# x kept as two halves on 128 partitions and the support matmuls alternating between two row tiles, in a decayed graph aggregation with layer norm

## Chip, cores and metric

The kernel runs on one core of a Trainium2 chip. The metric is the device time of one execution in microseconds (us). Before the change the median of three runs is 741.53 us (741.42 to 742.67).

## What is computed

`x` is 8192 x 64, `adj` an 8192 x 8192 matrix of zeros and ones in float32 (256 MB), `weight` 64 x 64, `bias` 64.

```
support = input @ weight
mask = (adj != 0).astype(support.dtype)
rank = jnp.cumsum(mask, axis=1)
deg = rank[:, -1:]
k = jnp.minimum(deg, float(MAX_NEIGH))          # MAX_NEIGH = 100
pos = rank - (deg - k)
w = mask * jnp.where(pos > 0, DECAY ** (k - pos), 0.0)   # DECAY = 0.5
out = w @ support + bias
return _layernorm(x + out, axis=-1)
```

The last neighbour of a row weighs 1, the one before it a half, and so on.

## The kernel before

The adjacency matrix is laid out as 8 slabs of 1024 rows; each slab is worked through in 64 blocks of 128 columns of `adj`, from the last block to the first. A block is a 128 x 1024 tile. Sixteen blocks are a pass, four a group, and one DMA of SyncE (SP) brings a group (2 MB) into one of the four slots of `adj_ring` (L161). A slab is two chains of 512 rows (`CHAINS`), each with its own PSUM banks `count` and `acc`.

**Main loop.** Per block VectorE (DVE) turns the 0/1 numbers into a bf16 `mask` (L333), of which there are sixteen buffers. Per block and chain TensorE (PE) does three matmuls of 512 columns: the rest of the count (L492), the next count (L453), and the weighted sum into `acc` with the block's `support` (L501). ScalarE (ACT) makes weights out of the counts (L262). SP refills a slot of the ring when its four blocks have been compared (it waits on `mask_ready`, L161). Behind each slab ACT scales `acc` and adds the bias (L272), DVE adds x (L355; for the last slab L423 straight from PSUM), PE turns the rows (L473), and DVE and GpSimd (POOL) do the layer norm. After the last slab that chain stands alone.

**Preamble.** Before the main loop can run, `support` must be there, in fp16 as an upper and a lower part, scaled by a power of two that depends on the largest absolute value of all of `support`:

- SP issues `weight` (L157), all of x transposed (L158, 64 x 8192 fp32, 2 MB, on partitions 0 to 63), then the first four groups of the adjacency matrix (L161) and the bias (L185).
- PE waits for `weight` and x and then does 64 fp32 matmuls (L439), one for each block of 128 rows of x: the stationary operand is 64 x 128 of x, the moving one the 64 x 64 weight matrix. Eight blocks fill one PSUM bank; there are `PREPS` = 8 banks (`prep_bank`), filled one after the other. Each bank's last matmul adds 1 to `sup_summed`. In the profile one such matmul is two pairs of a weight load (PEld) and a matmul.
- DVE takes the largest value of each bank as it comes (L294). In the same queue it also compares the first four groups, one group after bank 1, 3, 5 and 6 (counted from 0; L296 to L298, L328), each behind the wait for that group's load. Behind bank 7 it takes the largest of the eight (L300).
- PE turns that column (L445), DVE makes the two scales out of it (L302 to L313), PE spreads them (L447), ACT and DVE write the upper and the lower part of `support` (L252, L322), and PE starts the main loop (L463, L453) when four banks' lower parts are there (L461).

The order of the work on every engine is that of the code; semaphores alone tie the engines together.

```
if s in (1, 3, 5, PREPS - 2):
    compare_group(s // 2 if s % 2 else RING - 1)
```

Of the kernel before, what the change touches and what calls it, by code (L numbers as in the profile page):

```python
# [21 lines left out]
def bass_decayed_graph_layernorm(nc, x_columns, adj_blocks, weight, bias, out):  # L22
# [7 lines left out]
    fp32, bf16, fp16 = mybir.dt.float32, mybir.dt.bfloat16, mybir.dt.float16  # L30
    u16, i32 = mybir.dt.uint16, mybir.dt.int32
    ALU = mybir.AluOpType
# [3 lines left out]
    P = 128  # L36
    D, N = x_columns.shape
    BLOCKS = N // P
    SLABS, GROUPS, _, GROUP, ROWS = adj_blocks.shape
    CHAINS = 2  # L40
    RUN = ROWS // CHAINS
# [18 lines left out]
    PREP = RUN // D  # L60
    PREPS = BLOCKS // PREP
# [5 lines left out]
    with ExitStack() as ctx:  # L67
        def sb(name, shape, dt):
            return ctx.enter_context(nc.sbuf_tensor(name, shape, dt))
# [7 lines left out]
        adj_ring = [sb(f"adj_ring{r}", [P, GROUP, ROWS], fp32) for r in range(RING)]  # L77
        mask = [sb(f"mask{i}", [P, ROWS], bf16) for i in range(MASKS)]
        wts = [[sb(f"wts{c}_{i}", [P, RUN], bf16) for i in range(2)] for c in range(CHAINS)]
        x_cols = sb("x_cols", [D, N], fp32)  # L80
        w_sb = sb("w_sb", [D, D], fp32)
        sup_last = sb("sup_last", [P, PREP * D], fp32)
        largest = sb("largest", [P, PREPS], fp32)
        largest_row = sb("largest_row", [P, 1], fp32)
# [1 line left out]
        scales = sb("scales", [P, 2], fp32)  # L86
# [8 lines left out]
        bias_sb = sb("bias_sb", [P, 1], fp32)  # L95
        y = sb("y", [P, TILES, D], fp32)
        sums = [sb(f"sums{c}", [P, RUN], fp32) for c in range(CHAINS)]
# [8 lines left out]
        acc = [pb(f"acc{c}", [P, RUN], fp32) for c in range(CHAINS)]  # L106
        spare = [pb(f"spare{b}", [P, RUN], fp32) for b in range(8 - 2 * CHAINS)]
        prep_bank = count + acc + spare
        rows_turned = spare[:CHAINS]
        turned, spread_scales = count[0][0:1, 0:P], count[0][:, P:P + 2]  # L110

        def of_step(s, part):
            first = BLOCKS - (s + 1) * PREP
            return support[:, first:first + PREP, part, :]

        def upper(s):
# [8 lines left out]
        consts_made = sem("consts_made")  # L125
# [28 lines left out]

        @block.sync
        def _(sp):
            sp.dma_start(w_sb[:, :], weight).then_inc(w_loaded, 16)  # L157
            sp.dma_start(x_cols[:, :], x_columns).then_inc(cols_loaded, 16)  # L158

            def load(r, slab, group):  # L160
                return sp.dma_start(adj_ring[r][:, :, :],  # L161
# [20 lines left out]

            for r in range(RING):
                load(r, 0, r)
            sp.dma_start(bias_sb[D:P, :], bias.rearrange("(d a) -> d a", a=1))\  # L185
              .then_inc(bias_loaded, 16)
            with sp.Fori(1, PASSES) as q:
                load_pass(0, q)
# [13 lines left out]
        def _(pool):  # L202
# [17 lines left out]
                               fill=-1.0 - OWN, base=0, pattern=[[-1, P]], channel_multiplier=1)\  # L220
                .then_inc(consts_made, 1)
            pool.memset(ones_f[:, :], 1.0).then_inc(consts_made, 1)
            pool.memset(bias_sb[0:D, :], 0.0).then_inc(consts_made, 1)
            pool.memset(ident[:, :], 0.0).then_inc(const_steps, 1)
            pool.memset(minus_half[:, :], -0.5).then_inc(const_steps, 1)
            pool.wait_ge(const_steps, 6)
# [19 lines left out]
        def _(act):  # L246
# [18 lines left out]
            def copy_sums(slab, of=slice(0, P)):  # L265

                for c in range(CHAINS):
                    act.wait_ge(summed[c], slab + 1)
                    if not isinstance(slab, int) or slab > 0:

                        act.wait_ge(turns_made[c], slab)
                    act.activation(sums[c][of, :], acc[c][of, :], ACT.Identity, bias=bias_sb[of, 0:1],  # L272
                                   scale=scales[of, 1:2]).then_inc(sums_copied[c], 1)
# [6 lines left out]
                make_weights(slab)  # L280
                copy_sums(slab)
            make_weights(SLABS - 1)
            copy_sums(SLABS - 1, of=slice(D, P))


        @block.vector
        def _(dve):
# [61 lines left out]
                    if normed:  # L349
                        norm_step(norm_of, k)  # L350

            def add_x(slab, c):

                dve.wait_ge(sums_copied[c], slab + 1)
                dve.tensor_tensor(sums[c][0:D, :], sums[c][0:D, :],  # L355
                                  x_cols[:, bass.ds(slab * ROWS + c * RUN, RUN)], ALU.add)\
                   .then_inc(norm_steps, 1)

            def norm_waits(slab, number):
# [40 lines left out]
            with dve.Fori(1, PASSES) as q:  # L400
                compare_pass(0, q)

            def next_slab(slab, by_blocks=False):


                compare_pass(slab, 0)
                for c in range(CHAINS):
                    add_x(slab - 1, c)
                compare_pass(slab, 1)
                compare_pass(slab, NORM_AT, norm_of=slab - 1, by_blocks=by_blocks)  # L410
                with dve.Fori(NORM_AT + 1, PASSES) as q:
                    compare_pass(slab, q, by_blocks=by_blocks)

            next_slab(1)
            with dve.Fori(2, SLABS - 1) as slab:
                next_slab(slab)
            next_slab(SLABS - 1, by_blocks=True)
            for c in range(CHAINS):

                dve.wait_ge(summed[c], SLABS)  # L420
                dve.wait_ge(turns_made[c], SLABS - 1)
                first = (SLABS - 1) * ROWS + c * RUN
                dve.scalar_tensor_tensor(out=sums[c][0:D, :], in0=acc[c][0:D, :], scalar=scales[0:D, 1:2],  # L423
                                         in1=x_cols[:, first:first + RUN], op0=ALU.mult, op1=ALU.add)\
                   .then_inc(norm_steps, 1)
            for number in range(CHAINS + 1, NORM_STEPS + 1):
                norm_waits(SLABS - 1, number)
# [3 lines left out]
        @block.tensor  # L431
        def _(pe):
            mm = nc.tensor.matmul
            pe.wait_ge(w_loaded, 16)
            pe.wait_ge(cols_loaded, 16)
            for s in range(PREPS):
                for t in range(PREP):
                    tile = BLOCKS - (s + 1) * PREP + t
                    last = mm(prep_bank[s][:, t * D:(t + 1) * D], x_cols[:, tile * P:(tile + 1) * P],  # L439
                              w_sb[:, :], start=True, stop=True)  # L440
                last.then_inc(sup_summed, 1)
            pe.wait_ge(ones_made, 3)
            pe.wait_ge(consts_made, 5)
            pe.wait_ge(largest_found, 1)
# [114 lines left out]
```

## Time and profile before

| | |
|---|---|
| runs | 741.53 us median (741.42, 741.53, 742.67) |
| profiled execution, first to last instruction | 740.1 us, that is 1.4 us under the median; what lies around its span is not listed for it apart |
| PE busy | 703.8 us (95%) |
| ACT busy | 627.2 us (85%) |
| DVE busy | 407.1 us (55%) |
| DMA, mean over the span | 369 GB/s, engines over 90% busy in most slices |
| x transfer, issue to landing | 13.0 us |
| first support matmul | 14.71 us from the span's start |
| first matmul of the main loop | 49.35 us |

Busy time says where an engine works, not what the end waits for. The profile is read in stretches: the preamble up to 49.35 us, where DVE and ACT are mostly idle, and the main loop behind it.

### The profile page before, as it was taken

How to read it: one execution, taken by the hardware profiler on the slowest of the kernel's cores; microseconds unless marked ns; L12 is line 12 of the kernel's file. 1: busy time of each engine (PE TensorE's matmuls, PEld its weight loads, DVE VectorE, ACT ScalarE, POOL GpSimd, SP SyncE). 2: the span in 40 equal slices, each digit the busy share in tenths (PEclk: the TensorE clock that was granted, in tenths of full speed). 3: DMA queues.
4: the chain of work that ended last, by engine and by line, in shares of the span. 5: the costliest groups of instructions: out<-in, count | busy, mean ns of one | idle time of the engine just before them, and what ended most of it. 6: DMA issues, size and time to landing. Idle time of an engine off the chain costs nothing.

```text
span 740.1 us, 10773 instructions
## 1 busy us (share of the span) xinstructions
PE 703.8 (95%) x3227; PEld 288.4 (39%) x3291; DVE 407.1 (55%) x718; ACT 627.2 (85%) x1050; POOL 24.7 (3%) x33
## 2 busy tenths in 40 slices
PE   2969999999999999999999999999999999999995
PEld 2943333343333433343333433343333433334331
DVE  0565555556555655557555655557555565557523
ACT  0049999989999899989999899988999899998994
POOL 1000000001000100001000010001000010001001
PEclk9999999999999999999999999999999999999998
DMA  8987999999999999999999999999999999999500
GB/s 228 429 366 300 383 413 415 385 380 389 428 406 386 373 413 426 389 376 406 413 417 368 388 396 428 406 378 364 428 426 383 381 395 421 407 395 410 240 0 14
DMA packets 22844, 272.80 MB, mean 369 GB/s; under 512 B 2736, under 2 KB 2736, under 8 KB 7408
## 3 DMA queue, kind: packets, MB, share of 16 engines
q1 hardware_dynamic: 22272, 270.82, 91.7%
q0 software_dynamic: 560, 1.84, 0.6%
q8 instruction: 6, 0.10, 0.0%
q14 instruction: 6, 0.05, 0.0%
HBM read 270.55 MB, written 2.10 MB: 368 GB/s over the span
## 4 chain that ended last, share of the span: by engine, by line
issue 96%; POOL 3%; DVE 1%; POOLq 0%; DVEq 0%
POOL inv L231 2%; DVE result L394 1%; DVE mask L333 0%; POOLq L238 0%; POOL zeros L203 0%; POOL out L235 0%; POOLq L235 0%; POOL ones L204 0%; POOLq L231 0%; DVEq L368 0%; POOL after L210 0%; POOL after L216 0%; POOL rest L213 0%; POOL rest L219 0%; POOLq L234 0%
## 5 line engine op out<-in xcount | busy, mean ns | idle before, releaser
L262 ACT ACTIVATE wts<-count 128x512 uint16<-128x512 f32 x1024 | 610.6, 597 | 60.4 <-PE count L453 10.5
L333 DVE TENSOR_SCALAR mask<-adj_ring 128x1024 bf16<-128x1024 f32 x512 | 353.3, 693 | 279.2 <-PE count L492 259.4
L501 PE MATMUL acc<-wts,support 128*128 128x512 bf16 x1022 | 383.4, 378 | 3.3 <-ACT wts L262 2.1
L453 PE MATMUL count<-mask,after 128*128 128x512 bf16 x1000 | 380.0, 380 | 5.3 <-DVE support L322 4.2
L492 PE MATMUL count<-mask,rest 128*128 128x512 bf16 x986 | 374.4, 380 | 1.8 <-ACT wts L262 0.4
L492 PEld LDWEIGHTS count<-mask,rest 128*128 128x128 bf16 x1008 | 96.7, 96 | 313.3 <-ACT wts L262 310.8
L501 PEld LDWEIGHTS acc<-wts,support 128*128 128x128 f16 (+1 forms) x1032 | 100.4, 98 | 97.0 <-ACT wts L262 7.0
L453 PEld LDWEIGHTS count<-mask,after 128*128 128x128 bf16 x1024 | 99.2, 97 | 3.4 <-issue 0.6
L231 POOL TENSOR_TENSOR inv<-var,minus_half 128x8 f32<-128x8 f32 x8 | 16.6, 2072 | 695.9 <-DVE var L389 695.9
L252 ACT ACTIVATE support<-sup_last,scales 128x512 f16<-128x512 f32 x1 | 0.7, 722 | 26.4 <-DVE scales L317 26.4
L439 PE MATMUL count<-w_sb,x_cols 64*128 64x64 f32 x32 | 7.1, 418 | 14.7 <-DMA x_cols<-in_x_columns 14.7
L249 ACT ACTIVATE sup_last<-count 128x512 f32<-128x512 f32 x1 | 0.6, 597 | 16.2 <-PE count L439 16.2
L439 PE MATMUL spare<-w_sb,x_cols 64*128 64x64 f32 x64 | 13.9, 417 | 0.0
L439 PEld LDWEIGHTS spare<-w_sb,x_cols 64*128 64x128 f32 x64 | 13.8, 330 | 0.0
L439 PEld LDWEIGHTS count<-w_sb,x_cols 64*128 64x128 f32 x32 | 6.9, 329 | 14.7 <-issue 14.7
L423 DVE SCALAR_TENSOR_TENSOR sums<-acc,scales,x_cols 64x512 f32<-64x512 f32 x2 | 1.4, 739 | 19.3 <-PE acc L501 19.3
L272 ACT ACTIVATE sums<-acc,bias_sb,scales 128x512 f32<-128x512 f32 (+1 forms) x16 | 11.5, 774 | 0.0
L294 DVE TENSOR_REDUCE largest<-sup_last 128x1 f32<-128x512 f32 x1 | 0.7, 686 | 19.1 <-ACT sup_last L249 19.1
L379 DVE TENSOR_REDUCE y<-spare 128x256 f32<-128x512 f32 x16 | 10.9, 684 | 0.4 <-PE spare L473 0.4
L473 PE MATMUL spare<-ident,sums 128*128 128x128 f32 x64 | 9.7, 273 | 0.5 <-ACT sums L272 0.5
L473 PEld LDWEIGHTS spare<-ident,sums 128*128 128x128 f32 x64 | 7.9, 141 | 3.7 <-DVE sums L423 0.7
L355 DVE TENSOR_TENSOR sums<-sums,x_cols 64x512 f32<-64x512 f32 x14 | 8.9, 676 | 0.0
(51 smaller groups left out, 80.6 us busy)
## 6 DMA issues: line engine op xcount, KB each, us to landing
adj_ring<-in_adj_blocks SPq DMA_DIRECT2D x120, 2048.0 KB, 9.7
adj_ring<-in_adj_blocks SPq DMA_DIRECT2D x32, 512.0 KB, 7.5
x_cols<-in_x_columns SPq DMA_DIRECT2D x1, 2048.0 KB, 13.0
out<-result POOLq DMA_DIRECT2D x7, 256.0 KB, 7.5
out<-result SPq DMA_DIRECT2D x1, 256.0 KB, 2.0
w_sb<-in_weight SPq DMA_DIRECT2D x1, 16.0 KB, 1.9
bias_sb<-in_bias SPq DMA_DIRECT2D x1, 0.2 KB, 31.4
```

The costliest lines, as they stand in the source:

```text
L231: pool.tensor_tensor(inv[:, :], var[:, :], minus_half[:, :], ALU.pow).then_inc(inverted, 1)
L262: act.activation(wts[c][k % 2][:, :].bitcast(u16), count[c][:, :], ACT.Relu, scale=128.0).then_inc(wts_ready[c], 1)
L272: act.activation(sums[c][of, :], acc[c][of, :], ACT.Identity, bias=bias_sb[of, 0:1], scale=scales[of, 1:2]).then_inc(sums_copied[c], 1)
L333: dve.tensor_scalar(mask[k % MASKS][:, :], adj_ring[k // GROUP][:, k % GROUP, :], 0.0, None, ALU.not_equal).then_inc(mask_ready, 1)
L355: dve.tensor_tensor(sums[c][0:D, :], sums[c][0:D, :], x_cols[:, bass.ds(slab * ROWS + c * RUN, RUN)], ALU.add)\
L379: now = dve.tensor_reduce(y[:, c * RUN_TILES:(c + 1) * RUN_TILES, :], rows_turned[c][:, :].rearrange("p (t s d) -> p t d s", s=PARTS, d=D) ...
L394: now = tt(result[:, :, :], y[:, :, :], spread(inv), ALU.mult)
L439: last = mm(prep_bank[s][:, t * D:(t + 1) * D], x_cols[:, tile * P:(tile + 1) * P], w_sb[:, :], start=True, stop=True)
L453: mm(count[c][:, :], after[:, :], mask[k % MASKS][:, c * RUN:(c + 1) * RUN], start=False, stop=True, skip_group_check=True).then_inc(count ...
L473: turn = nc.tensor.transpose(rows_turned[c][:, t * P:(t + 1) * P], sums[c][:, t * P:(t + 1) * P], ident[:, :])
L492: count_rest = mm(count[c][:, :], rest[:, :], mask[k % MASKS][:, rows], start=False, stop=True, skip_group_check=True)
L501: add = mm(acc[c][:, rows], support[:, bass.ds(blk, 1), :, :].rearrange("p b s d -> p (b s d)"), wts[c][k % 2][:, rows], start=False, stop ...
```

## The change

x is held on 128 partitions: rows 0 to 4095 (as columns) on partitions 0 to 63, rows 4096 to 8191 on partitions 64 to 127, brought by two DMAs of 64 partitions and 16 KB per partition; the weight matrix is loaded twice, once for each half. The support matmuls go over two banks at a time, and alternate between a block of the second half (partitions 64 to 127) and one of the first (partitions 0 to 63). Even banks hold the second half of the blocks, odd banks the first half (`first_of`). `sup_summed` goes up by 2 behind each two banks. The bias goes to partitions 0 to 63 of `bias_sb` and the zeros to 64 to 127; ACT and DVE swap partition halves in the last slab's end, and `add_x` reads the half of x in which the slab lies, so DVE's loop over slabs becomes two loops. POOL gets two waits around the memset of `bias_sb`.

```diff
-        x_cols = sb("x_cols", [D, N], fp32)
-        w_sb = sb("w_sb", [D, D], fp32)
+        x_cols = sb("x_cols", [P, N // 2], fp32)
+        w_sb = sb("w_sb", [P, D], fp32)
...
+        def first_of(s):
+
+            return (BLOCKS if s % 2 == 0 else BLOCKS // 2) - (s // 2 + 1) * PREP
+
         def of_step(s, part):
-            first = BLOCKS - (s + 1) * PREP
+            first = first_of(s)
...
-            sp.dma_start(w_sb[:, :], weight).then_inc(w_loaded, 16)
-            sp.dma_start(x_cols[:, :], x_columns).then_inc(cols_loaded, 16)
+            for h in range(2):
+                sp.dma_start(w_sb[h * D:(h + 1) * D, :], weight).then_inc(w_loaded, 16)
+            for h in range(2):
+                sp.dma_start(x_cols[h * D:(h + 1) * D, :], x_columns[:, h * N // 2:(h + 1) * N // 2])\
+                  .then_inc(cols_loaded, 16)
...
-            sp.dma_start(bias_sb[D:P, :], bias.rearrange("(d a) -> d a", a=1))\
+            sp.dma_start(bias_sb[0:D, :], bias.rearrange("(d a) -> d a", a=1))\
...
-            pool.memset(bias_sb[0:D, :], 0.0).then_inc(consts_made, 1)
+            pool.wait_ge(consts_made, 3)
+            pool.memset(bias_sb[D:P, :], 0.0).then_inc(consts_made, 1)
+            pool.wait_ge(consts_made, 4)
...
-            copy_sums(SLABS - 1, of=slice(D, P))
+            copy_sums(SLABS - 1, of=slice(0, D))
...
-            def add_x(slab, c):
+            def add_x(slab, c, upper):
 
                 dve.wait_ge(sums_copied[c], slab + 1)
-                dve.tensor_tensor(sums[c][0:D, :], sums[c][0:D, :],
-                                  x_cols[:, bass.ds(slab * ROWS + c * RUN, RUN)], ALU.add)\
+                of = slice(D, P) if upper else slice(0, D)
+                first = (slab - SLABS // 2 if upper else slab) * ROWS + c * RUN
+                dve.tensor_tensor(sums[c][of, :], sums[c][of, :], x_cols[of, bass.ds(first, RUN)], ALU.add)\
                    .then_inc(norm_steps, 1)
...
-            next_slab(1)
-            with dve.Fori(2, SLABS - 1) as slab:
-                next_slab(slab)
-            next_slab(SLABS - 1, by_blocks=True)
+            next_slab(1, False)
+            with dve.Fori(2, SLABS // 2 + 1) as slab:
+                next_slab(slab, False)
+            with dve.Fori(SLABS // 2 + 1, SLABS - 1) as slab:
+                next_slab(slab, True)
+            next_slab(SLABS - 1, True, by_blocks=True)
...
-                dve.scalar_tensor_tensor(out=sums[c][0:D, :], in0=acc[c][0:D, :], scalar=scales[0:D, 1:2],
-                                         in1=x_cols[:, first:first + RUN], op0=ALU.mult, op1=ALU.add)\
+                dve.scalar_tensor_tensor(out=sums[c][D:P, :], in0=acc[c][D:P, :], scalar=scales[D:P, 1:2],
+                                         in1=x_cols[D:P, first:first + RUN], op0=ALU.mult, op1=ALU.add)\
...
-            pe.wait_ge(w_loaded, 16)
-            pe.wait_ge(cols_loaded, 16)
-            for s in range(PREPS):
+            pe.wait_ge(w_loaded, 32)
+            pe.wait_ge(cols_loaded, 32)
+            for s in range(0, PREPS, 2):
+
                 for t in range(PREP):
-                    tile = BLOCKS - (s + 1) * PREP + t
-                    last = mm(prep_bank[s][:, t * D:(t + 1) * D], x_cols[:, tile * P:(tile + 1) * P],
-                              w_sb[:, :], start=True, stop=True)
-                last.then_inc(sup_summed, 1)
+                    for h in (1, 0):
+                        col = (first_of(s + 1 - h) + t) * P - h * N // 2
+                        last = mm(prep_bank[s + 1 - h][:, t * D:(t + 1) * D],
+                                  x_cols[h * D:(h + 1) * D, col:col + P], w_sb[h * D:(h + 1) * D, :],
+                                  start=True, stop=True)
+                last.then_inc(sup_summed, 2)
```

PE's queue in the preamble before, with the banks' numbers: each bank is filled by itself.

```order
0 L431 UNCONDITIONAL_BRANCH [waits barrier_Pool_Activation_PE_DVE_SP_release]
1 L439 MATMUL count0<-w_sb,x_cols 128x64 [waits cols_loaded,w_loaded]
2 L439 MATMUL count0<-w_sb,x_cols 128x64 x7
3 L439 MATMUL count1<-w_sb,x_cols 128x64 x8
4 L439 MATMUL acc0<-w_sb,x_cols 128x64 x8
5 L439 MATMUL acc1<-w_sb,x_cols 128x64 x8
```

The same place of the changed kernel: the matmuls go to two banks in turn (`count0` takes blocks of the second half, `count1` of the first), so the banks 0 and 1 are full at the same time, then 2 and 3, and so on.

```order
0 L443 UNCONDITIONAL_BRANCH [waits barrier_Pool_Activation_PE_DVE_SP_release]
1 L453 MATMUL count0<-w_sb,x_cols 128x64 [waits cols_loaded,w_loaded]
2 L453 MATMUL count1<-w_sb,x_cols 128x64
3 L453 MATMUL count0<-w_sb,x_cols 128x64
4 L453 MATMUL count1<-w_sb,x_cols 128x64
5 L453 MATMUL count0<-w_sb,x_cols 128x64
```

SP's queue at the start of the changed kernel:

```order
1 L162 DMA w_sb<-in_weight 64x64 x2
2 L164 DMA x_cols<-in_x_columns 64x4096 x2
3 L168 DMA adj_ring<-in_adj_blocks 128x4096 x4
4 L192 DMA bias_sb<-in_bias 64x1
```

Two issues are new, one of the weight and one of x, and all four adjacency loads stand behind both.

DVE's queue between the banks 4 and 7 of the changed kernel (the names of the banks are `spare`, the two reductions of the first row those of banks 4 and 5):

```order
8 L303 TENSOR_REDUCE largest<-spare 128x1 [waits sup_summed] x2
9 L342 TENSOR_SCALAR mask<-adj_ring 128x1024 [waits adj_loaded2]
10 L342 TENSOR_SCALAR mask<-adj_ring 128x1024 x3
11 L303 TENSOR_REDUCE largest<-spare 128x1 [waits sup_summed]
12 L342 TENSOR_SCALAR mask<-adj_ring 128x1024 [waits adj_loaded3]
13 L342 TENSOR_SCALAR mask<-adj_ring 128x1024 x3
14 L303 TENSOR_REDUCE largest<-spare 128x1 [waits sup_summed]
```

This order is the same as before; the reduction of bank 7 stands behind the compares of the fourth group, and those behind its load and behind the reduction of bank 6.

## Rows read from the trace of the kernel before

**Rows 1.** The profile's page: span, busy time of the engines, DMA in 40 slices.
```profile
span 740.1 us, 10773 instructions
PE 703.8 (95%) x3227; PEld 288.4 (39%) x3291; DVE 407.1 (55%) x718; ACT 627.2 (85%) x1050; POOL 24.7 (3%) x33
DMA  8987999999999999999999999999999999999500
```
**Rows 2.** Waits, whole span: who waited for whom, total us, times, longest.
```profile
DVE mask L333 <- PE count L492: 259.4, 426, 2.2
ACT wts L262 <- PE count L453: 10.5, 24, 1.4
```
**Rows 3.** Timeline of the preamble, SP and PE: start, duration, instruction, count.
```profile
0.94 0.58 SPq L157 DMA_DIRECT2D w_sb<-in_weight  x1
1.57 0.58 SPq L158 DMA_DIRECT2D x_cols<-in_x_columns  x1
2.20 2.20 SPq L161 DMA_DIRECT2D adj_ring<-in_adj_blocks  x4
14.71 7.06 PE L439 MATMUL count<-w_sb,x_cols 64*128 64x64 f32 x32 [14.71 <-DMA x_cols<-in_x_columns]
21.57 7.03 PE L439 MATMUL acc<-w_sb,x_cols 64*128 64x64 f32 x32
28.40 13.86 PE L439 MATMUL spare<-w_sb,x_cols 64*128 64x64 f32 x64
```
**Rows 4.** The same timeline, DVE, from bank 5 to the end of its reductions.
```profile
36.07 2.49 DVE L333 TENSOR_SCALAR mask<-adj_ring 128x1024 bf16<-128x1024 f32 x4
38.88 0.69 DVE L294 TENSOR_REDUCE largest<-spare 128x1 f32<-128x512 f32 x1 [0.32 <-PE spare L439]
39.49 2.49 DVE L333 TENSOR_SCALAR mask<-adj_ring 128x1024 bf16<-128x1024 f32 x4
42.29 0.69 DVE L294 TENSOR_REDUCE largest<-spare 128x1 f32<-128x512 f32 x1 [0.32 <-PE spare L439]
```
**Rows 5.** Windows: busy times, PEclk, DMA share, GB/s; x transfer, adjacency loads, early loop.
```profile
4.50:12.50 8.00, 0.00 (x0) 0.00 (x0) 0.00 (x0) 0.00 (x0) 0.10 (x1) 1.00 0.96 197
15.00:33.00 18.00, 18.00 (x86) 18.00 (x86) 8.26 (x13) 0.60 (x1) 0.00 (x0) 1.00 1.01 431
53.90:58.50 4.60, 4.60 (x23) 1.74 (x21) 2.57 (x4) 4.12 (x7) 0.00 (x0) 1.00 0.01 4
```
**Rows 6.** Source L161: the first load (issued 2.2), then the third and fourth (3.3, 4.0).
```profile
DMA to landing us min/median/max: 17.1/17.1/17.1
...
DMA to landing us min/median/max: 25.7/28.7/31.7
```
**Rows 7.** Weight loads of one support matmul, and of the scales' matmul of two columns.
```profile
14.69 0.50 PEld L439 LDWEIGHTS count<-w_sb,x_cols 64*128 64x128 f32 x2 [14.69 <-issue]
44.59 0.50 PEld L447 LDWEIGHTS count<-exponent,ones_f 1*128 1x128 f32 x2 [1.22 <-DVE exponent L313]
```
**Rows 8.** PE's timeline at the start of the main loop, and in its second slab.
```profile
49.35 0.63 PE L453 MATMUL count<-mask,after 128*128 128x512 bf16 x1 [4.17 <-DVE support L322]
49.78 0.63 PE L463 MATMUL count<-ones,seed 128*128 128x512 bf16 x1
...
53.88 0.38 PE L501 MATMUL acc<-wts,support 128*128 128x512 bf16 x1
...
137.57 0.38 PE L492 MATMUL count<-mask,rest 128*128 128x512 bf16 x1
...
138.22 0.38 PE L492 MATMUL count<-mask,rest 128*128 128x512 bf16 x1
```
**Rows 9.** DMA issues, adjacency groups: count, KB each, median us to landing.
```profile
adj_ring<-in_adj_blocks SPq DMA_DIRECT2D x120, 2048.0 KB, 9.7
```
**Rows 10.** The page's costliest groups, where x is added on DVE: busy us, mean ns, idle.
```profile
L423 DVE SCALAR_TENSOR_TENSOR sums<-acc,scales,x_cols 64x512 f32<-64x512 f32 x2 | 1.4, 739 | 19.3 <-PE acc L501 19.3
L355 DVE TENSOR_TENSOR sums<-sums,x_cols 64x512 f32<-64x512 f32 x14 | 8.9, 676 | 0.0
```

More of the change, by code:

```diff
@@ L401, in _, with next_slab @@
                 compare_pass(0, q)
-            def next_slab(slab, by_blocks=False):
+            def next_slab(slab, upper, by_blocks=False):
                 compare_pass(slab, 0)
                 for c in range(CHAINS):
-                    add_x(slab - 1, c)
+                    add_x(slab - 1, c, upper)
                 compare_pass(slab, 1)
@@ L421, in _ @@
                 dve.wait_ge(turns_made[c], SLABS - 1)
-                first = (SLABS - 1) * ROWS + c * RUN
-                dve.scalar_tensor_tensor(out=sums[c][0:D, :], in0=acc[c][0:D, :], scalar=scales[0:D, 1:2],
-                                         in1=x_cols[:, first:first + RUN], op0=ALU.mult, op1=ALU.add)\
+                first = (SLABS // 2 - 1) * ROWS + c * RUN
+                dve.scalar_tensor_tensor(out=sums[c][D:P, :], in0=acc[c][D:P, :], scalar=scales[D:P, 1:2],
+                                         in1=x_cols[D:P, first:first + RUN], op0=ALU.mult, op1=ALU.add)\
                    .then_inc(norm_steps, 1)
```

## Prediction

> **What bounds the kernel now.** I read the page first, then the waits over the whole span, then the timeline of the first 55 us, then windows of the DMA. The page shows PE busy for 95% of the span, and the DMA engines busy nearly everywhere as well [rows 1]. The waits tell which of the two leads: DVE, the only reader of the loads, waits 259.4 us in 426 places for PE to free a mask, and ACT waits only 10.5 us for counts; no wait of DVE for a load stands beside them [rows 2]. PE issues a matmul of 512 columns every 0.216 us: one chain's three take 137.57 to 138.22, 0.65 us [rows 8]. Four blocks of two chains are then 5.2 us, and a group of 2.10 MB at the 431 GB/s of an undisturbed stretch takes 4.9 us [rows 5]. So the main loop is PE's, with the DMA 6% behind it, and its length does not change if it starts sooner or later. The change touches nothing in it that is late.
>
> What is left is the preamble, 49.35 us up to the first matmul of the loop [rows 8]. PE waits 14.71 us for x, then does 128 pairs of weight load and matmul (64 matmuls of two pairs each) up to 42.3 us [rows 3]. DVE's last reduction, bank 7's, starts at 42.29, 0.32 us after DVE was free, and was released by PE [rows 4]. From there to 49.35 is a chain of dependent steps that the change leaves alone. What the end of the kernel sees is therefore **the start of bank 7's reduction, 42.29 us**. Three things must be there for it: PE's last two banks, the fourth adjacency group (its compares stand ahead in DVE's queue), and DVE itself.
>
> **The change, part by part.**
>
> *DMA issues.* One issue takes 0.63 us from start to start (0.94, 1.57, 2.20) [rows 3]. The second weight load puts the first x load 0.63 us later; the second x load and the adjacency issues behind it are hidden, because the first x half moves for some 5 us. So x and all that follows it in the DMA queue come 0.63 us later, if the x bytes move at the same rate.
>
> *The x transfer.* During x the DMA moves 197 GB/s with its engines busy for 0.96 of the time; the adjacency groups, which go to 128 partitions, move at 431 [rows 5]. x goes to 64 partitions, and both new transfers do too. I take the same rate for both: 2 MB at 197 is 10.6 us, and x is there at 14.71 + 0.63 = 15.34. The bound on the other side is 431 GB/s, 4.9 us, or 5.7 us sooner; it is rival 2. The Trainium skill (SBUF — State Buffer, "Can I just issue two DMAs to hit both halves?") says that two transfers on the two partition halves gain some 6% over one; by that figure, an estimate, the x part would be 0.6 us shorter and the new issue paid back. The first half of that page's reasoning agrees with the trace, 197 against 431; that the second half doesn't come at full rate no run here shows yet.
>
> *The support matmuls.* PE's spacing is (28.40 - 14.71)/64 = 0.214 us per pair [rows 3]. What sets it? One fp32 weight load pair takes 0.50 us from start to end when the matmuls stream 64 columns, and 0.50 us when they stream two [rows 7]. The moving columns don't matter, so the weight loads (128 columns of x) are the bound. The change halves the stage if loads of the two row tiles run beside each other: 0.107 per pair. It does nothing if weight loads go one after the other whichever tile they are for: 0.214. These are the two bounds, and no row shows two row tiles at work. I take 0.107: the two tiles read other partitions and write other banks. The Trainium skill (TensorEngine Tiling (Array Packing), "Key Properties") says that different tiles can execute weight loads and matmuls in parallel; another page of it (TensorE: Matmul & The Clock Gate, "The mechanism") lets weight loads overlap only the matmuls in flight of another row group, which against a bound of loads alone would give nothing, rival 1's time.
>
> The stage takes 42.26 - 14.71 = 27.55 us now (28.40 + 13.86 is its end) [rows 3], that is 127 steps of 0.214 and 0.4 for the last matmul itself; DVE starts 0.03 later [rows 4]. With pace p both last banks are there at 15.34 + 127p + 0.4 (15.8 + 127p with DVE's start), and with 0.107 that is 29.4 us, 12.9 sooner.
>
> *What is late next: the fourth load.* It was issued at 3.95 and landed 31.7 us later, at 35.7; the third at 3.3 + 25.7 = 29.0 [rows 6]. Shifted by 0.63: 29.6 and 36.3. DVE compares the third group at 29.7 to 32.1, reduces bank 6, which is ready, by 32.8, and waits for the fourth load. Its four compares take 2.49 us [rows 4]: 36.3 to 38.8. Bank 7's reduction then starts at **38.8 instead of 42.29: 3.5 us sooner**. Of PE's 12.9 us, 9.4 are lost to this load. PE is then idle from 29.4 to about 39.8.
>
> *Clock.* The loop's first matmuls stand 0.43 us apart and last 0.63; from 53.9 they last 0.38, as at 137 us, where they stand 0.216 apart [rows 8]: PE enters the loop at 1.2 GHz and rises to 2.4 after 4.5 us, though the window that begins at 15 prints a granted clock of 1.00 [rows 5]. With a longer idle time ahead it enters at 1.2 again, so I cost the clock at nothing. Should it rise in the support stage, that is hidden behind the load; and a rise in the loop 1 us sooner or later is worth 0.5 us, in the range.
>
> *The rest.* In the loop, the second pass's loads are issued when groups have been compared; the DMA moves 4 GB/s from 53.9 to 58.5 [rows 5], so there is room to start 3.5 us sooner. A load then lands 9.7 us after its issue [rows 9], and its slot is wanted again after 16 blocks, 20.8 us: cover enough. DVE's x additions are 14 of 0.68 us and the last slab's two of 0.74, same width on other partitions [rows 10]: nothing. DVE's extra loop code is hidden by its 259 us of waits and sixteen masks of lead; a fetch of some us there costs nothing. POOL's two waits lie at 4 us, wanted at 43: nothing. The second weight load is small.
>
> *Sum.* 740.1 - 3.5 = 736.6 for the span; the profiled execution lies 1.4 us under the median of the runs, so 741.5 - 3.5 = **738.0 us**.
>
> **Rivals.**
>
> *1. Weight loads stay serial; slower.* Pace 0.214: PE's last banks are there 0.63 us later than now, at 42.9. But now banks 6 and 7 come together. Before, DVE did bank 6 and the fourth group's compares at 38.88 to 41.98, while PE filled bank 7; now these 3.1 us (42.29 - 38.88 - 0.32 = 3.1) stand behind PE's end: bank 7's reduction starts at 46.0, 3.7 us later: **745.3**. It hurts from the pace at which 15.8 + 127p + 3.1 passes 42.29: 0.184 us. Below 0.157 (bank 6 there by 35.7, reduced when the load lands) the load decides and my forecast holds whole. For it: the row that shows loads as the bound, and one stream of loads per engine. Against: disjoint rows of the array.
>
> *2. x comes at full rate.* If the 197 GB/s come of the 32 KB per partition, or the two halves move beside each other, x and all loads come 5.7 us sooner: the fourth at 30.6, bank 7's reduction at 33.1, 9.2 us sooner: **732.3**. Against: the two transfers stand in one queue, one behind the other.
>
> *3. The head start is given back.* The DMA then leads PE somewhere in the loop, since it is only 6% faster: **741.5**, no change. Against: DVE never waits for a load now.
>
> *Within my forecast:* the fourth load took 6.7 us behind the third, the first three 4.85 apart [rows 6]. Whatever held it for 1.8 us may fall elsewhere: then 736.2.
>
> **How the numbers follow.** My forecast 0.60, rival 1 0.25, rival 2 0.07, rival 3 0.08. Forecast alone: 736.2 (no extra 1.8 us in the fourth load) to 739.0 (a shift of 1 us in place of 0.63, and 0.5 for the clock). The range must take in rival 1: 736.0 to 745.7; rival 2 is left out. 0.2% is 1.5 us, about what a measurement of this kernel can tell from no change: faster 0.67 (forecast and rival 2), same 0.08, slower 0.25.
>
> **What would show it.** Right: support matmuls of the two halves 0.11 apart on average, ending near 29.4; DVE idle before the fourth group's compares, released by the DMA at about 36.3; first loop matmul at about 45.9; the loop's length unchanged. Pace 0.214 and a first loop matmul at 53 would be rival 1. x landing near 10 us would be rival 2. A wait of DVE for loads in the loop would be rival 3. Wrong altogether would be a first loop matmul at 45.9 with an unchanged end.

## The result and the profile after

The changed kernel takes 737.68 us (737.3 to 738.25, four runs) against 741.97 for the kernel before on the same chip (741.42 to 742.67, four runs): ratio 0.9944, 95% interval 0.993 to 0.9958. That is 4.3 us less, and the span of the profiled execution went from 740.1 to 735.8. 738.0 was predicted. Every run compared with an interval here is a fast one; an experiment of one run has no interval, and is read by its trace.

PE's support stage and the waits, from the timeline of the changed kernel (start, duration, instruction, count):

```profile
2.20 1.23 SPq L164 DMA_DIRECT2D x_cols<-in_x_columns  x2
3.47 2.17 SPq L168 DMA_DIRECT2D adj_ring<-in_adj_blocks  x4
14.95 3.68 PE L453 MATMUL count<-w_sb,x_cols 64*128 64x64 f32 x32 [14.95 <-DMA x_cols<-in_x_columns]
18.39 3.65 PE L453 MATMUL acc<-w_sb,x_cols 64*128 64x64 f32 x32
21.80 7.06 PE L453 MATMUL spare<-w_sb,x_cols 64*128 64x64 f32 x64
```

These answer to [rows 3]. PE starts 0.24 us later and steps 3.41 us for 32 pairs of weight load and matmul (18.39 to 21.80), 0.107 a pair where it was 0.214. The stage ends at 28.86 instead of 42.26. DVE's rows of the same stretch, which answer to [rows 4]:

```profile
24.58 2.50 DVE L342 TENSOR_SCALAR mask<-adj_ring 128x1024 bf16<-128x1024 f32 x4 [0.32 <-DMA adj_ring<-in_adj_blocks]
27.00 1.28 DVE L303 TENSOR_REDUCE largest<-spare 128x1 f32<-128x512 f32 x2
30.72 2.50 DVE L342 TENSOR_SCALAR mask<-adj_ring 128x1024 bf16<-128x1024 f32 x4 [2.44 <-DMA adj_ring<-in_adj_blocks]
33.13 0.68 DVE L303 TENSOR_REDUCE largest<-spare 128x1 f32<-128x512 f32 x1
35.66 2.50 DVE L342 TENSOR_SCALAR mask<-adj_ring 128x1024 bf16<-128x1024 f32 x4 [1.84 <-DMA adj_ring<-in_adj_blocks]
38.08 0.68 DVE L303 TENSOR_REDUCE largest<-spare 128x1 f32<-128x512 f32 x1
```

The releaser in the brackets has changed: where PE released DVE's reductions, the DMA now releases DVE's compares. Bank 7's reduction starts at 38.08, 4.21 us sooner than at 42.29, although PE was done at 28.86. PE's next instruction of its own waits 10.2 us for it. Everything behind keeps its length (the first matmul on a mask, L468, at 45.13 against 49.35 [rows 8], which the rows ahead call the first of the loop: 4.22 us):

```profile
45.13 0.63 PE L468 MATMUL count<-mask,after 128*128 128x512 bf16 x1
...
49.23 0.58 PE L468 MATMUL count<-mask,after 128*128 128x512 bf16 x1
49.65 0.38 PE L516 MATMUL acc<-wts,support 128*128 128x512 bf16 x1
```

From the first mask matmul to the end it was 690.8 us and is 690.7. The loop again enters at 1.2 GHz (0.63 us per matmul) and changes to 2.4 (0.38) 4.5 us later, as before [rows 8]; the granted clock that the profile prints is 1.00 for both stretches (45 to 47, 49.7 to 52), so the level is read from the matmuls. In the waits over the span DVE waits 266.4 us in 433 places for PE, against 259.4 in 426 [rows 2]; seven waits of about the same sum stand under another name in the profile of before:

```profile
DVE mask L333 <- remote: 7.4, 7, 1.1
```

So PE's hold on DVE in the loop is unchanged, and the only loads DVE waits for are the three above (4.6 us in all).

### The profile page after: what moved, and what is told of

Read it like the earlier page. It is cut to its first block, busy times and chain, and to the rows that moved or that the text cites. A ratio compares the mean times of both kernels' runs of the same rounds, so it can differ in the third digit from the quotient of the medians.

```text
span 735.8 us, 10840 instructions
## 1 busy us (share of the span) xinstructions
PE 694.7 (94%) x3291; PEld 274.7 (37%) x3291; DVE 407.2 (55%) x718; ACT 627.1 (85%) x1050; POOL 24.8 (3%) x33
## 3 DMA queue, kind: packets, MB, share of 16 engines
q0 software_dynamic: 560, 1.84, 0.6%
## 4 chain that ended last, share of the span: by engine, by line
PE 85%; issue 7%; DMA 4%; DVE 1%; ACT 1%; SPq 1%; POOL 0%; POOLq 0%; ACTq 0%; DVEq 0%
PE count L468 28%; PE count L507 28%; PE acc L516 28%; DMA adj_ring<-in_adj_blocks 4%; PE spare L488 1%; PE count L478 1%; ACT wts L271 1%; PE acc L483 0%; DVE support L331 0%; DVE mask L342 0%; POOL inv L240 0%; SPq L168 0%; DVE result L404 0%; SPq L164 0%; SPq L162 0%
## 5 line engine op out<-in xcount | busy, mean ns | idle before, releaser
L342 DVE TENSOR_SCALAR mask<-adj_ring 128x1024 bf16<-128x1024 f32 x512 | 353.5, 693 | 283.2 <-PE count L507 266.4
L516 PE MATMUL acc<-wts,support 128*128 128x512 bf16 (+1 forms) x1032 | 387.2, 378 | 2.1 <-ACT wts L271 2.1
L468 PE MATMUL count<-mask,after 128*128 128x512 bf16 x1024 | 389.0, 380 | 0.0
L507 PE MATMUL count<-mask,rest 128*128 128x512 bf16 x1008 | 382.7, 380 | 0.2
L468 PEld LDWEIGHTS count<-mask,after 128*128 128x128 bf16 x1024 | 99.2, 97 | 3.4 <-issue 0.6
L453 PE MATMUL count<-w_sb,x_cols 64*128 64x64 f32 x32 | 3.7, 420 | 14.9 <-DMA x_cols<-in_x_columns 14.9
L478 PE MATMUL count<-ones,seed 128*128 128x512 bf16 x16 | 6.5, 407 | 4.1 <-DVE support L331 3.8
L460 PE MATMUL count<-ident,largest_row 128*1 128x128 f32 x1 | 0.4, 372 | 10.2 <-DVE largest_row L309 10.2
L453 PEld LDWEIGHTS count<-w_sb,x_cols 64*128 64x128 f32 x32 | 3.5, 327 | 14.9 <-issue 14.9
```

The costliest lines, as they stand in the source:

```text
L342: dve.tensor_scalar(mask[k % MASKS][:, :], adj_ring[k // GROUP][:, k % GROUP, :], 0.0, None, ALU.not_equal).then_inc(mask_ready, 1)
L453: last = mm(prep_bank[s + 1 - h][:, t * D:(t + 1) * D], x_cols[h * D:(h + 1) * D, col:col + P], w_sb[h * D:(h + 1) * D, :], start=True, st ...
L468: mm(count[c][:, :], after[:, :], mask[k % MASKS][:, c * RUN:(c + 1) * RUN], start=False, stop=True, skip_group_check=True).then_inc(count ...
L478: mm(count[c][:, :], seed[:, :], ones[:, :], start=True, stop=True, skip_group_check=True)
L507: count_rest = mm(count[c][:, :], rest[:, :], mask[k % MASKS][:, rows], start=False, stop=True, skip_group_check=True)
L516: add = mm(acc[c][:, rows], support[:, bass.ds(blk, 1), :, :].rearrange("p b s d -> p (b s d)"), wts[c][k % 2][:, rows], start=False, stop ...
```

## Experiments

Two theories were to be told apart at each step. **Theory:** PE's weight loads run side by side when they are for different row tiles, which frees PE long before it is needed; the gain is then set by the adjacency loads that stand ahead of bank 7's reduction in DVE's queue. **Rivals:** the faster stage comes of the layout; the loads on DVE's path are incidental; the rest of PE's gain is lost elsewhere.

**What sets PE's pace** (`e4_loads_twice`, on the kernel before; one run):

```diff
-                    last = mm(prep_bank[s][:, t * D:(t + 1) * D], x_cols[:, tile * P:(tile + 1) * P],
-                              w_sb[:, :], start=True, stop=True)
+                    for m in range(2):
+                        last = mm(prep_bank[s][:, t * D + m * 32:t * D + (m + 1) * 32],
+                                  x_cols[:, tile * P:(tile + 1) * P], w_sb[:, m * 32:(m + 1) * 32],
+                                  start=True, stop=True)
```

> The kernel before, with each support matmul split into two of 32 moving columns, the 128 columns of x loaded as weights for both: same moving columns in all, twice the weight loads. Theory (the weight loads set the spacing): still 0.214 us per pair, twice the pairs, the stage 55 us instead of 27.5 and the whole 769.5. Rival (the moving columns set it, or load and stream add up): spacing 0.107 per pair and no change of the whole, or in between at 0.16 and 755.

Measured: 768.77 us. Its PE timeline:

```profile
14.57 13.83 PE L440 MATMUL count<-w_sb,x_cols 64*128 64x32 f32 x64 [14.57 <-DMA x_cols<-in_x_columns]
28.22 13.84 PE L440 MATMUL acc<-w_sb,x_cols 64*128 64x32 f32 x64
41.87 27.49 PE L440 MATMUL spare<-w_sb,x_cols 64*128 64x32 f32 x128
```

64 pairs in 13.65 us: 0.213 each, with half the moving columns. The pace goes by the number of pairs of weight load and matmul, not by the columns that stream. That it is the load in the pair that takes the time is argued from this and from [rows 7]: no run changed the 128 columns of a load, so a fixed cost of each pair within a row tile is not ruled out.

**Alternating, or the layout?** (`e1_tiles_apart`, the changed kernel with the two loops exchanged, so that a whole bank is of one row tile)

```diff
-                for t in range(PREP):
-                    for h in (1, 0):
+                for h in (1, 0):
+                    for t in range(PREP):
```

> The changed kernel with one thing undone: the two halves of x stay on 128 partitions, but the support matmuls fill one bank from one row tile and then the other bank from the other, so two neighbours in PE's queue are always of the same tile. Theory (weight loads of different row tiles run side by side, those of one tile in series): spacing 0.214 us again, the last two banks there at 14.95 + 27.55 = 42.5; both counts still come together, so bank 6's reduction and the fourth group's compares (3.1 us) follow behind PE's end and bank 7's reduction starts at 45.6 instead of 38.1. That is 7.5 us above the changed kernel and 3.3 above the kernel before: 745.3. Rival (the faster stage comes of the layout, the other partitions or the shorter rows of x, not of alternating): spacing stays 0.107 and the time that of the changed kernel, 737.7.

Measured: 739.5 us (738.59 to 740.61), ratio 0.9967 (0.9955 to 0.9979); 745.3 was expected. PE's timeline at the first bank's start, and at a change of tile between banks 1 and 2:

```profile
15.06 5.63 PE L453 MATMUL count<-w_sb,x_cols 64*128 64x64 f32 x29 [15.06 <-DMA x_cols<-in_x_columns]
20.27 0.47 PE L453 MATMUL acc<-w_sb,x_cols 64*128 64x64 f32 x1
20.48 0.42 PE L453 MATMUL count<-w_sb,x_cols 64*128 64x64 f32 x1
20.54 0.42 PE L453 MATMUL acc<-w_sb,x_cols 64*128 64x64 f32 x1
20.70 0.42 PE L453 MATMUL count<-w_sb,x_cols 64*128 64x64 f32 x1
20.76 0.42 PE L453 MATMUL acc<-w_sb,x_cols 64*128 64x64 f32 x1
```

The new tile's matmuls begin while the old tile's last are still in turn: both step 0.21 us, interleaved (20.48 and 20.70; 20.54 and 20.76). The weight loads do the same:

```profile
20.38 0.33 PEld L453 LDWEIGHTS count<-w_sb,x_cols 64*128 64x128 f32 x1
20.44 0.33 PEld L453 LDWEIGHTS acc<-w_sb,x_cols 64*128 64x128 f32 x1
20.59 0.33 PEld L453 LDWEIGHTS count<-w_sb,x_cols 64*128 64x128 f32 x1
```

PE is done at 37.05, so the stage takes 22.0 us instead of 27.55. The seven changes of tile save these 5.6 us, 0.8 each, which the expectation had left out; within a tile the pace is 0.213. So neighbours of different tiles overlap even when there are few of them. DVE's rows show what rival 1 of the prediction had priced, the work that stands behind PE's end when two banks are counted together:

```profile
37.08 0.69 DVE L303 TENSOR_REDUCE largest<-spare 128x1 f32<-128x512 f32 x1 [1.55 <-PE spare L453]
37.69 2.49 DVE L342 TENSOR_SCALAR mask<-adj_ring 128x1024 bf16<-128x1024 f32 x4
40.10 0.68 DVE L303 TENSOR_REDUCE largest<-spare 128x1 f32<-128x512 f32 x1
```

Bank 6 is reduced at PE's end, bank 7 3.0 us later; 3.1 was the prediction's figure.

**The slower case itself** (`e9_one_tile_first`: the tile changes once)

```diff
-            for s in range(0, PREPS, 2):
-
-                for t in range(PREP):
-                    for h in (1, 0):
+            for h, s in [(h, s) for h in (1, 0) for s in range(0, PREPS, 2)]:
+                for t in range(PREP):
+                    if True:
...
-                last.then_inc(sup_summed, 2)
+                if h == 0:
+                    last.then_inc(sup_summed, 2)
```

> The changed kernel, but PE does all matmuls of the second half of x first, then all of the first half, so the row tile changes once instead of with every matmul; banks are still counted two at a time. Theory (run e1_tiles_apart showed 0.213 us within a tile and about 0.8 us saved at each of seven changes of tile): the stage takes 27.55 - 0.85 = 26.7 us, the last two banks are there at 41.7, bank 6's reduction and the fourth group's compares (3.05 us) follow, bank 7's reduction starts at 44.75: 2.5 us later than in the kernel before, 744.3. Rival (what PE saves comes of the layout): below 741.8, like e1_tiles_apart at 739.5 or the changed kernel at 737.7.

Measured: 745.48 us against 741.96, ratio 1.0048 (1.0035 to 1.0062): slower, as the theory has it and by 1.2 us more than expected. The stage ends at 42.05 (35.02 + 7.03):

```profile
15.31 3.64 PE L452 MATMUL count<-w_sb,x_cols 64*128 64x64 f32 x16 [15.31 <-DMA x_cols<-in_x_columns]
...
35.02 7.03 PE L452 MATMUL spare<-w_sb,x_cols 64*128 64x64 f32 x32
```

It takes 26.7 us, 0.8 less than before with its one change of tile. Apart from that change, the layout gives nothing, and neither does the other rival that the changed kernel leaves open, that neighbours write to different PSUM banks: here, and in the kernel before, PE goes from bank to bank within one tile and gains nothing by it. DVE's timeline tells of the 1.2:

```profile
32.56 0.69 DVE L303 TENSOR_REDUCE largest<-sup_last 128x1 f32<-128x512 f32 x1 [32.56 <-ACT sup_last L258]
...
40.97 2.48 DVE L342 TENSOR_SCALAR mask<-adj_ring 128x1024 bf16<-128x1024 f32 x4
43.38 0.68 DVE L303 TENSOR_REDUCE largest<-spare 128x1 f32<-128x512 f32 x1
43.98 2.48 DVE L342 TENSOR_SCALAR mask<-adj_ring 128x1024 bf16<-128x1024 f32 x4
46.38 0.68 DVE L303 TENSOR_REDUCE largest<-spare 128x1 f32<-128x512 f32 x1
```

No DVE row behind its first has a bracket: since no bank is counted before the second half of the stage, DVE's eight reductions and sixteen compares, 14 us of work, run without a pause from 32.56. Bank 6's reduction starts 1.3 us behind PE's end because of them, bank 7's 3.0 behind that. A same-tile order thus costs twice: PE's time, and DVE's work that can't begin.

**Is it the fourth load?** (`e2_defer4_after` on the changed kernel, `e3_defer4_before` the same edit on the kernel before)

```diff
-                    if s in (1, 3, 5, PREPS - 2):
+                    if s in (1, 3, 5):
 
-                        compare_group(s // 2 if s % 2 else RING - 1)
+                        compare_group(s // 2)
...
             for s in range(PREPS):
                 lower(s)
+            compare_group(3)
```

> The changed kernel, but DVE compares the fourth adjacency group behind the lower parts of support, so bank 7's reduction no longer stands behind the fourth load. Theory (the fourth load sets the preamble's end): bank 7's reduction starts behind the third group's compares (from 30.72) and bank 6's reduction, at 33.8 instead of 38.08: 4.3 us sooner, 733.4. Rival (DVE's own work or PE sets it and the load comes along by chance): no gain, or a loss of up to 2.5 us, the compares' time, now on the way into the loop.

> The same edit as in e2, made on the kernel before. Theory (there PE's last bank sets the preamble's end, DVE was free 0.3 us before it): bank 7's reduction starts at 42.29 as before, no change, 742.0 within 0.3. Rival (the compares in DVE's queue are what costs in both kernels): some 2 us or more faster than before.

Measured: 732.79 us (ratio 0.9878, 0.9863 to 0.9893) on the changed kernel, 741.86 (ratio 1.0, 0.9991 to 1.0009) on the one before. One edit is worth 4.9 us below the changed kernel's 737.68 and nothing before it. In the first, DVE's rows read:

```profile
30.56 2.50 DVE L342 TENSOR_SCALAR mask<-adj_ring 128x1024 bf16<-128x1024 f32 x4 [2.31 <-DMA adj_ring<-in_adj_blocks]
32.98 1.28 DVE L303 TENSOR_REDUCE largest<-spare 128x1 f32<-128x512 f32 x2
```

Both last banks are reduced from 32.98 on, bank 7 4.5 us sooner; the third load is now what DVE waits for. In the other kernel bank 7's reduction stays at 42.33, released by PE:

```profile
42.33 0.69 DVE L294 TENSOR_REDUCE largest<-spare 128x1 f32<-128x512 f32 x1 [2.72 <-PE spare L440]
```

The edit takes two things from DVE's path at once, the wait for the load (1.84 us) and the four compares behind it (2.4 us from their start to bank 7's reduction); `e5_x_one_transfer` below moves the load alone.

**Both loads out of the way** (`e6_defer34_after`: the compares of groups three and four both behind the lower parts)

```diff
-                    if s in (1, 3, 5, PREPS - 2):
+                    if s in (1, 3):
...
+            compare_group(2)
+            compare_group(3)
```

> The changed kernel, with the compares of the third and the fourth group both moved behind the lower parts of support. Theory: with no load ahead of it, bank 7's reduction starts when PE's last banks are there and bank 6 is reduced, 28.9 + 0.6 = 29.5 instead of 38.08: 8.6 us less, 729.1. The loop then starts near 36.1 and needs the fifth group (landing 40.5) from 41 on, with nothing to spare. Rival (the loads are then so little ahead that DVE, and behind its sixteen masks PE, waits for them in the loop): bank 7's reduction at 29.5 all the same, but the whole not below e2_defer4_after's 732.8.

Measured: 728.78 us, ratio 0.9823 (0.9809 to 0.9836). PE's end is the bound again:

```profile
28.88 1.29 DVE L303 TENSOR_REDUCE largest<-spare 128x1 f32<-128x512 f32 x2 [0.68 <-PE spare L455]
```

So the 9.2 us that PE's stage gained and the changed kernel did not use (13.4 against 4.2) can nearly all be had: bank 7 starts at about 29.5. Starting the loop 8.6 us sooner still adds no wait for loads in it, against the rival: DVE waits 0.3 us for the DMA in the whole span.

**Why x comes when it does.** Three edits of SP's queue: x laid out by the host as 128 rows and brought by one transfer (`e5_x_one_transfer`), the kernel before with x in two transfers to the same 64 partitions (`e8_x_two_same_half`), and the kernel before with the second weight load alone (`e10_weight_twice`). The last two are one run each. The diffs show SP's edit; the waits, shapes and the host's layout that go with it are left out.

```diff
-            for h in range(2):
-                sp.dma_start(x_cols[h * D:(h + 1) * D, :], x_columns[:, h * N // 2:(h + 1) * N // 2])\
-                  .then_inc(cols_loaded, 16)
+            sp.dma_start(x_cols[:, :], x_columns).then_inc(cols_loaded, 16)
```

```diff
-            sp.dma_start(x_cols[:, :], x_columns).then_inc(cols_loaded, 16)
+            for h in range(2):
+                sp.dma_start(x_cols[:, h * N // 2:(h + 1) * N // 2], x_columns[:, h * N // 2:(h + 1) * N // 2])\
+                  .then_inc(cols_loaded, 16)
```

```diff
-            sp.dma_start(w_sb[:, :], weight).then_inc(w_loaded, 16)
+            for h in range(2):
+                sp.dma_start(w_sb[h * D:(h + 1) * D, :], weight).then_inc(w_loaded, 16)
```

> The changed kernel, with x laid out by the host as 128 rows (a pure layout), so that one transfer brings it to all 128 partitions; the engines' work is the same. Theory (the 200 GB/s of x come of reaching only half the partitions at a time, and the two transfers go one behind the other): x moves at about 430 GB/s, is there about 5 us sooner, at 9.8, and so are the four adjacency loads behind it; the fourth lands at 30.7, bank 7's reduction starts at 33.2: 4.9 us less, 732.8. Rival (x is slow because of its source or its long rows): x still lands near 14.8, and the time stays 737.7.

> The kernel before, with x still on partitions 0 to 63 but brought by two transfers of 16 KB per partition. Theory (the rate comes of the partitions, not of the row's length or the number of transfers; the second issue is hidden): the two move 200 GB/s, x is there within 0.3 us of the 14.7 of before, and the whole stays at 742. Rival (shorter rows move faster, which would be why x came 0.4 us sooner than I had worked out for the changed kernel): x there at 14.3 or below.

> The kernel before, with the second weight load of the change alone (to the other partitions, not read). Theory (one issue more ahead of x costs 0.63 us, as the prediction had it): x there at 15.3, the stage and the loop 0.6 us later. Rival (part of the issue step is hidden, since the first packets start slowly anyway): x there at 14.9 to 15.0.

Measured: 732.79 us for `e5_x_one_transfer` (ratio 0.988, 0.9864 to 0.9895), 742.1 and 742.53 for the other two. Windows (busy times, granted clock, DMA share, GB/s) of the stretch in which x moves, for `e5_x_one_transfer`:

```profile
4.50:9.50 5.00, 0.00 (x0) 0.00 (x0) 0.00 (x0) 0.00 (x0) 0.29 (x1) 1.00 0.99 413
```

and for `e8_x_two_same_half`:

```profile
4.50:12.50 8.00, 0.00 (x0) 0.00 (x0) 0.00 (x0) 0.00 (x0) 0.10 (x1) 1.00 0.97 199
```

The second also has 16 KB per partition and moves at 199 GB/s like the 32 KB rows of before (197, [rows 5]); the first, on all 128 partitions, at 413. The same stretch of the changed kernel, with its two transfers to the two halves, prints 219: the first x half lands at 10.0, the second at 14.8, one behind the other. The source lies in one piece both before (197) and in `e5_x_one_transfer` (413), so its layout isn't the cause. The rate goes with the partitions that one transfer reaches. PE's first matmul stands at 10.22 in `e5_x_one_transfer`, at 14.37 with two transfers to one half, at 15.51 with the second weight load, against 14.71 before and 14.95 after. So the weight issue costs 0.8 us in this run (0.63 had been reckoned) and the second x transfer gives 0.3 back, the rival of `e8_x_two_same_half` in a small way. From the first x issue to PE's first matmul it is 13.1 us before, 12.8 with two transfers to one half and 12.8 in the changed kernel, so in these runs what is given back comes with the split, whichever half the second transfer goes to. Other executions of the same x loads start PE from 14.93 to 15.31, so tenths of this size are at the limit of what single runs tell. In `e5_x_one_transfer` DVE's queue is that of the changed kernel:

```profile
30.46 2.50 DVE L340 TENSOR_SCALAR mask<-adj_ring 128x1024 bf16<-128x1024 f32 x4 [1.85 <-DMA adj_ring<-in_adj_blocks]
32.88 0.68 DVE L301 TENSOR_REDUCE largest<-spare 128x1 f32<-128x512 f32 x1
```

The fourth load comes 5.2 us sooner and bank 7's reduction starts 5.2 us sooner, with the same wait (1.85) and the same compares between. PE's stage, done 4.7 us sooner too (24.1), is not what DVE waits for in either. This shows the load as what sets the changed kernel's preamble.

**Together** (`e7_x_one_defer34` is `e5_x_one_transfer` with the edit of `e6_defer34_after`; `e11_x_first` also issues x ahead of the weights, as the diff shows against `e7_x_one_defer34`)

```diff
-            for h in range(2):
-                sp.dma_start(w_sb[h * D:(h + 1) * D, :], weight).then_inc(w_loaded, 16)
             sp.dma_start(x_cols[:, :], x_columns).then_inc(cols_loaded, 16)
+            for h in range(2):
+                sp.dma_start(w_sb[h * D:(h + 1) * D, :], weight).then_inc(w_loaded, 16)
```

> e5 and e6 together. Theory (x's transfer and DVE's queue are two separate costs that add, and the loads lead by as much as in e6, since they too come 5 us sooner): x at 9.8, PE's end at 23.9, bank 7's reduction at 24.5: 13.6 us less than the changed kernel, 724.1. Rival (the DMA's rate, 4.9 us for a group against PE's 5.2, becomes the bound early in the loop): above 726.

> e7_x_one_defer34 with x's single transfer issued ahead of the two weight loads. Theory (PE's end is what the preamble now ends on, and it follows x's landing): the transfer is issued 1.25 us sooner and so are x's landing, PE's stage and bank 7's reduction; 723.2 against 724.4. Rival (the start-up of the transfer swallows it, or the weights land late behind x): no change, 724.4.

Measured: 724.39 us (ratio 0.9762, 0.9748 to 0.9775) and 722.92 (ratio 0.9746, 0.9732 to 0.9759). PE's and DVE's rows of the last:

```profile
9.17 3.68 PE L453 MATMUL count<-w_sb,x_cols 64*128 64x64 f32 x32 [9.17 <-DMA w_sb<-in_weight]
...
30.80 0.63 PE L468 MATMUL count<-mask,after 128*128 128x512 bf16 x1
```

```profile
23.14 1.29 DVE L301 TENSOR_REDUCE largest<-spare 128x1 f32<-128x512 f32 x2 [0.74 <-PE spare L453]
```

The two costs add: 4.9 us and 8.9 us below the changed kernel by themselves, 13.3 together. In `e11_x_first` the first mask matmul stands at 30.80 instead of 49.35; the weights, now behind x, are what PE waits for last. It is the fastest of all, 18.5 us below the 741.46 of before in the same comparison.

## Why the prediction was right, and which terms were off

- **What bounds it.** That the loop keeps its length and the end follows bank 7's reduction held to 0.1 us: 4.21 us at the reduction, 4.22 at the first mask matmul, 4.3 in the span. That it held so closely is in part luck: over all thirteen traces the part from the first mask matmul to the end takes 689.9 to 691.6 us.
- **PE's pace.** 0.107 was taken and is measured. The reading of [rows 7] (0.50 us for a load pair, two columns or 64), that the streamed columns don't matter, is borne out by `e4_loads_twice`. The second half, that loads of two tiles run beside each other, stood on no row and was a choice between two values; `e1_tiles_apart` and `e9_one_tile_first` show 0.213 again within a tile. The Trainium skill (TensorEngine Tiling (Array Packing), "Key Properties") has different tiles execute weight loads in parallel. The 0.107 agrees with it. The Trainium skill's page TensorE: Matmul & The Clock Gate, "The mechanism", has weight loads overlap matmuls in flight when the row group differs. The prediction had made of this a gain of nothing, and the loads of the two tiles that start 0.06 us apart in `e1_tiles_apart` (20.38, 20.44) show that this doesn't follow.
- **What is late next.** The fourth load, as forecast: DVE waits 1.84 us for it. `e5_x_one_transfer` moves the loads by 5.2 us and bank 7's reduction with them; `e2_defer4_after` against `e3_defer4_before` shows that the load and its compares cost nothing as long as PE was the bound, and 4.5 us at bank 7's reduction once it wasn't.
- **The size.** 3.5 us were predicted and 4.2 came at bank 7's reduction. The term that was mis-sized is the shift of the DMA queue, +0.63 us for x and for every load behind it. x came 0.24 us later, the first adjacency load 0.4 and the fourth not at all: it was issued at 5.2 and landed 30.4 us later, at 35.6, against 35.7 before, where 36.3 was forecast (third and fourth load):

```profile
DMA to landing us min/median/max: 26.0/28.2/30.4
```

For x the weight's issue costs its step and splitting x gives some of it back, as far as single runs tell; why the fourth load kept its time no run shows. The Trainium skill (SBUF — State Buffer, "Can I just issue two DMAs to hit both halves?") measured 6% for two transfers on the two halves. The net of nothing that the prediction made of it, an estimate, is nearer to the measured 0.24 than 0.63 is, though `e8_x_two_same_half` shows the same gain without the second half. The same section of the Trainium skill has one transfer over all 128 partitions as the only way to reach all the ports; the 413 GB/s of `e5_x_one_transfer` agree.
- **The time itself.** 738.0 against 737.68 is nearer than the sum deserves: 3.5 us less were forecast and 4.3 came, and the kernel before took 741.97 in this comparison where the forecast had started from 741.5.
- **The extra 1.8 us of the fourth load** did fall elsewhere, onto the third (its compares start at 30.72, 6.1 us behind the second's 24.58), but what came behind kept the delay, so the 1.8 were not won as the prediction had allowed for.
- **Clock, x additions, POOL's waits, DVE's new loop:** nothing, as costed.
- **Rivals.** 1 needs loads in series; with them (`e9_one_tile_first`) the kernel takes 745.48, where 745.3 was worked out. That the two are so close is luck: PE was done at 42.05, not 42.9, and 1.3 us of DVE's own backlog stand in its place ahead of the 3.0 for bank 6 and the compares. 2 did not happen with two transfers (219 GB/s in the stretch above) and did with one (`e5_x_one_transfer`: 413 GB/s, 5.2 us sooner at bank 7's reduction). 3 is refuted even for a loop that starts 18.5 us sooner.

## What to carry to other kernels

When a stage is made twice as fast, ask first what else the next step waits for, and look in that engine's own queue: here two thirds of PE's 13.4 us were lost to prefetch work placed ahead of a reduction that was on the path, and moving that work was worth more than the change itself. An order that used to fill an engine's idle time turns into the bound when the wait it filled goes away. Two transfers to the two partition halves are no substitute for one transfer to all 128 partitions.

## What the runs showed of the hardware

- A pair of an fp32 weight load of 128 columns and its matmul takes 0.213 us in one row tile, with 64 or 32 moving columns, and two pairs take 0.213 us when neighbours alternate between two row tiles of 64.
- PE's queue lets a new row tile's first loads and matmuls run beside the old tile's last ones: some three or four pairs at each change in `e1_tiles_apart`, 0.8 us saved per change.
- One transfer to 64 partitions moves 197 GB/s, two to the same 64 199, two to the two halves 219 and one to all 128 413, for the same 2 MB.
- 27.5 us of unbroken fp32 matmuls did not leave PE at 2.4 GHz for the loop: its first matmuls, 7 us later, last 0.63 us. The length of that slow beginning (first mask matmul to the first that lasts 0.38) varies from run to run: 4.5 us before and after, 3.1 in `e5_x_one_transfer` (39.92 to 43.02), 3.1 to 5.7 over all. `e5_x_one_transfer` takes 689.9 us from its first mask matmul to the end against 690.7 in the changed kernel, 0.8 less, which is what its sum by bank 7 leaves over (5.2 against 6.0 in the span). It is not the whole of it: `e3_defer4_before` has 3.1 too, and 690.7.
